# Macaron block (MoE FFN, attention, MoE FFN) on one core: GpSimd applies the gates of two experts, q and k are staged doubled, the first score heads stand among the last V units

## The diff under test

What it does, part by part:

1. **Gates.** For the first two experts VectorE's `back` only adds b2 (`tensor_scalar`) and no longer waits for `gb`. GpSimd multiplies by the gates in SBUF: 4 multiplications on `acc`, 4 on `ysc`. `back(0,0)` and `back(0,1)` stand ahead of the copy to `gT`.
2. **Staging.** Each part of a unit is written twice, so that a pair of heads lies in memory as its tile needs it: 4 DMAs of 256 KB for a unit. A pair is fetched in 2 DMAs of 512 KB.
3. **Attention, its start.** q and k units 8 to 15 stand in twos with two V units, 8 V units remain behind them, and the first score heads run among the last four. V units from 16 on are copied by ScalarE and VectorE in turns. The normalisation is ordered anew among them.
4. **Last expert of an FFN.** `back_pe(0)` stands ahead of `output(5)`, `back_pe(1)` ahead of `output(6)`; VectorE's `back(4)` stands ahead of `front(6)`.
5. **Kernel start and tables.** Four matmuls on zeros ahead of the first wait of TensorE; ScalarE's first activation is a gelu; one exp and one gelu on a single column stand ahead of the attention and of the second FFN.

```diff
-        qkd = nc.dram_tensor("qk_parts", [2, 2, H, KD, TOK], F32, kind="Internal").ap()
+        qkd = nc.dram_tensor("qk_parts", [2, H, KD, 4, TOK], F32, kind="Internal").ap()
...
-                pe.wait_ge(n.lo, g - 1)
+                pe.wait_ge(n.lo, g if n.k == 1 else g - 1)
...
-            with sp.Fori(0, E // 2 - 1) as i:
+            def refill(i):
...
-                    sp.wait_ge(F.scaled, i * 8 + (S0 + 4 * (u + 1)))
+                    if isinstance(i, int):
+                        sp.wait_ge(F.gated, (GR + 1, 2 * GR)[u])
+                    else:
+                        sp.wait_ge(F.scaled, i * 8 + (S0 + 4 * (u + 1)))
                     load_gates(sp, F, i * 2 + (u + 2), u)
+
+            refill(0)
+            with sp.Fori(1, E // 2 - 1) as i:
+                refill(i)
...
-                    if s == 2 * GR - 2:
-                        back_pe(pe, F.after, 0)
+                    if s >= 2 * GR - 3:
+                        back_pe(pe, F.after, s - 2 * GR + 3)
                     output(i, s)
-                back_pe(pe, F.after, 1)
                 output(i, 2 * GR - 1)
...
+            def gate_first(tt):
+                if tt == 0:
+                    pool.wait_ge(F.gb[0], 16)
+                pool.wait_ge(F.scaled, S0 + tt + 1)
+                a = acc[:, tt * 512:(tt + 1) * 512]
+                nc.gpsimd.tensor_tensor(a, a, gb[:, 0, tt * 512:(tt + 1) * 512], ALU.mult).then_inc(F.gated, 1)
+
+            def gate_second(s):
+                tt = s % GR
+                if tt == 0:
+                    pool.wait_ge(F.gb[1], 16)
+                pool.wait_ge(F.scaled, S0 + s + 1)
+                y = ysc[:, s % 2, :]
+                nc.gpsimd.tensor_tensor(y, y, gb[:, 1, tt * 512:(tt + 1) * 512], ALU.mult).then_inc(F.gated, 1)
+
             def first():
                 pool.wait_ge(F.whi, 2)
                 low_weights(F, 1)
-                pool.wait_ge(F.scaled, S0 + 3)
                 weights(0, 2)
-                for s in range(GR, 2 * GR):
+                gate_first(0)
+                pool.wait_ge(F.gated, 1)
+                gate_second(4)
+                pool.wait_ge(F.gated, 2)
+                add(0, 4)
+                for tt in range(1, GR):
+                    gate_first(tt)
+                for s in range(GR + 1, 2 * GR):
+                    gate_second(s)
+                    pool.wait_ge(F.gated, s + 1)
                     add(0, s)
                     weights(0, s)
                 if F.f == 0:
...
 
             def back(i, s):
                 u, tt = s // GR, s % GR
+                dve.wait_ge(F.y, i * 8 + (s + 1 + Y0))
+                if isinstance(i, int) and i == 0:
+                    into = acc[:, tt * 512:(tt + 1) * 512] if s < GR else ysc[:, s % 2, :]
+                    if s >= GR + 2:
+                        dve.wait_ge(F.acc, s + A0 - 1 - GR)
+                    nc.vector.tensor_scalar(into, bank(Y_BANKS[s % 4]), b2_sb[:, u:u + 1], None,
+                                            ALU.add).then_inc(F.scaled, 1)
+                    return
                 if tt == 0:
                     dve.wait_ge(F.gb[u], i * 16 + 16)
-                dve.wait_ge(F.y, i * 8 + (s + 1 + Y0))
-                if isinstance(i, int) and i == 0 and s < GR:
-                    into = acc[:, tt * 512:(tt + 1) * 512]
-                else:
-                    into = ysc[:, s % 2, :]
-                    if not (isinstance(i, int) and i == 0 and s < GR + 2):
-                        dve.wait_ge(F.acc, i * 8 + (s + A0 - 1 - GR))
-                nc.vector.scalar_tensor_tensor(into, bank(Y_BANKS[s % 4]), b2_sb[:, bass.ds(i * 2 + u, 1)],
+                dve.wait_ge(F.acc, i * 8 + (s + A0 - 1 - GR))
+                nc.vector.scalar_tensor_tensor(ysc[:, s % 2, :], bank(Y_BANKS[s % 4]), b2_sb[:, bass.ds(i * 2 + u, 1)],
                                                gb[:, u, tt * 512:(tt + 1) * 512], ALU.add,
                                                ALU.mult).then_inc(F.scaled, 1)
 
...
+                back(0, 0)
+                back(0, 1)
                 dve.wait_ge(F.gT, 1)
                 nc.vector.tensor_copy(gT[:, :], bank(5)[:, P:2 * P]).then_inc(F.gTs, 1)
-                for s in range(2 * GR):
-                    if s > 0:
-                        front(0, s + SKEW)
+                front(0, 4)
+                for s in range(2, 2 * GR):
+                    front(0, s + SKEW)
                     back(0, s)
...
+                back(i, 4)
                 front(i, 6)
-                back(i, 4)
+                residual_dve(dve, m, 0)
                 back(i, 5)
+                if m.k == 1:
+                    statistics_dve(dve, m, 0)
                 dve.wait_ge(F.y, i * 8 + (6 + Y0))
                 chunks(i, 7, (0, 1))
-                residual_dve(dve, m, 0)
+                if m.k == 1:
+                    scaled_dve(dve, m, 0)
                 chunks(i, 7, (2, 3))
+                back(i, 6)
                 if m.k == 1:
-                    statistics_dve(dve, m, 0)
-                    back(i, 6)
-                    scaled_dve(dve, m, 0)
+                    residual_dve(dve, m, 1)
                     back(i, 7)
-                    residual_dve(dve, m, 1)
                     low_dve(dve, m, 0)
                     statistics_dve(dve, m, 1)
                 else:
-                    back(i, 6)
+                    residual_dve(dve, m, 1)
                     back(i, 7)
-                    for g in range(1, GR):
-                        residual_dve(dve, m, g)
+                    residual_dve(dve, m, 2)
+                    residual_dve(dve, m, 3)
...
-        PAIR_DMAS = 16
+        PAIR_DMAS = 2
+        ST = 4 * 16
...
+        def value_bank(unit):
+            return (7, 2, 6)[unit % 3] if unit < VA else (6, 7)[unit % 2]
...
-                for hh in range(2):
-                    for block in range(4):
-                        rows = slice(hh * 64 + block * KD, hh * 64 + (block + 1) * KD)
-                        q_part = qkd[0, block // 2, 2 * p + hh, :, cols]
-                        k_part = qkd[1, block % 2, 2 * p + hh, :, cols]
-                        sp.dma_start(qs[rows, u, :].bitcast(F32), q_part).then_inc(s_pair[u], 16)
-                        sp.dma_start(ks[rows, u, :].bitcast(F32), k_part).then_inc(s_pair[u], 16)
+                for what, tile in enumerate((qs, ks)):
+                    rows = qkd[what, 2 * p:2 * p + 2, :, :, cols].rearrange("h k j n -> (h k j) n")
+                    sp.dma_start(tile[:, u, :].bitcast(F32), rows).then_inc(s_pair[u], 16)
...
+                heads = slice(hg * 8, hg * 8 + 8)
                 for part, st in enumerate((sthi, stlo)):
-                    dst = qkd[what, part, rows, :, g * 512:(g + 1) * 512].rearrange("h k n -> (h k) n")
-                    sp.dma_start(dst, st[:, n % 4, :].bitcast(F32)).then_inc(s_st[n % 4], 16)
+                    for copy in range(2):
+                        block = (2 * part + copy, 2 * copy + part)[what]
+                        dst = qkd[what, heads, :, block, g * 512:(g + 1) * 512].rearrange("h k n -> (h k) n")
+                        sp.dma_start(dst, st[:, n % 4, :].bitcast(F32)).then_inc(s_st[n % 4], 16)
...
+                if half == 0 and t % TPG == 0:
+                    pe.wait_ge(n.lo, t // TPG + 1)
+                if 3 <= unit < VA:
+                    pe.wait_ge(s_va, unit - 2)
+                elif VA <= unit < VA + 2:
+                    pe.wait_ge(s_va, unit - 1)
+                elif unit >= VA + 2 and unit % 2 == 0:
+                    pe.wait_ge(s_va, VA + (unit - VA) // 2)
+                elif unit >= VA + 2:
+                    pe.wait_ge(s_vd, (unit - VA - 1) // 2)
+                w = slice(half * 512, (half + 1) * 512)
+                cols = slice(t * P, (t + 1) * P)
...
-            scores([0])
-            scores([1, 2])
+            queries(0)
+            back_pe(pe, n, 3)
+            values(0)
+            values(1)
+            for u in range(1, 8):
+                queries(u)
+                values(2 * u)
+                values(2 * u + 1)
+                if u in (1, 3, 5):
+                    forward_pe(pe, n, (u + 1) // 2)
+            for u in range(8, len(UNITS), 2):
+                queries(u)
+                queries(u + 1)
+                values(u + 8)
+                values(u + 9)
+            for unit in range(24, 28):
+                values(unit)
+            pe.wait_ge(n.res, GR)
+            scores([0, 1])
+            values(28)
+            values(29)
+            pe.wait_ge(s_qklo, len(UNITS))
+            scores([2])
+            values(30)
+            values(31)
             scores([3, 4])
+            pe.wait_ge(s_va, VA + (VALL - VA) // 2)
+            pe.wait_ge(s_vd, (VALL - VA) // 2)
+            pe.wait_ge(s_wo, 16)
...
+            nc.scalar.activation(warm[:, 1:2], mhalf[:, 0:1], ACT.Exp)
             high_act(act, norms[1], 0)
...
+            def high_part(n):
```

(63 more changed lines are left out.)

75 lines of the change are left out of this document (42 added, 33 removed).

## The computation

```python
x = x + 0.5 * ffn(layernorm(x))     # x: 2 x 1024 x 128, so 2048 tokens
x = x + attention(layernorm(x))     # 16 heads, key 16, value 64
x = x + 0.5 * ffn(layernorm(x))

def attention(x):
    q, k, v = einsum('bnd,hkd->bnhk', x, wq), ..., ...
    sim = einsum('bnkh,bmhk->bnhm', q, k)
    attn = softmax(sim * 0.25, axis=1)
    return einsum('bnhv,dhv->bnd', einsum('bnhm,bmhv->bnhv', attn, v), wo)

def ffn(x):                          # 8 experts, the best 2 of them weighted
    probs = softmax(x @ Wr + br);  vals, idx = top_k(probs, 2)
    for e in range(8):
        we = sum(vals / (sum(vals) + eps) * (idx == e))
        acc += we[:, None] * (gelu(x @ W1[e] + b1[e]) @ W2[e] + b2[e])
    return acc / (sum of we + eps)
```

## Where the time went without the edit

| | before |
|---|---|
| median of 3 runs | 831.8 us (830.87 to 832.42) |
| profiled execution | 831.21 us, span 829.4 us |
| TensorE busy | 782.1 us, 94% of the span |
| VectorE, ScalarE, GpSimd busy | 672.9, 623.5, 182.1 us |
| mean granted TensorE clock | 0.985 |

### Profiler output for the unedited kernel

The page is one execution under the profiler, slowest core; times in us unless marked ns, Lnnn a source line. Parts: engine busy times, 40 slices in busy tenths (PEclk is TensorE's granted clock), DMA queues, the critical chain, the costliest instruction groups (busy, mean ns, idle before and its releaser), DMA issues.

```text
span 829.4 us, 11972 instructions
## 1 busy us (share of the span) xinstructions
PE 782.1 (94%) x3618; PEld 468.8 (57%) x3618; DVE 672.9 (81%) x1344; ACT 623.5 (75%) x1025; POOL 182.1 (22%) x247
## 2 busy tenths in 40 slices
PE   5979999999796999999999999999999879999997
PEld 4658888888583233333333333333359668888885
DVE  5757888879835899999999888888866678888886
ACT  4847777776376899999998888888855657776763
POOL 3102533333300111111111111211122013333333
PEclk9989999999998999999999999999999999999999
DMA  5041212110159222221232111222000040212111
GB/s 169 1 155 51 102 51 101 51 51 1 51 194 260 51 55 52 52 51 52 77 77 52 34 47 30 44 52 51 1 2 1 21 158 33 98 51 101 51 51 51
DMA packets 28486, 54.67 MB, mean 66 GB/s; under 512 B 8336, under 2 KB 13840, under 8 KB 26384
## 3 DMA queue, kind: packets, MB, share of 16 engines
q1 hardware_dynamic: 28432, 54.01, 22.2%
HBM read 44.42 MB, written 9.57 MB: 65 GB/s over the span
## 4 chain that ended last, share of the span: by engine, by line
PE 85%; DVE 6%; DMA 3%; ACT 2%; issue 1%; SPq 1%; POOL 1%; POOLq 0%; DVEq 0%; ACTq 0%
PE ps L864 28%; PE ps L850 10%; PE ps L350 7%; PE ps L352 7%; PE ps L351 7%; PE ps L361 6%; PE ps L362 6%; PE ps L363 6%; PE ps L871 4%; DVE hlo L595 2%; DMA gb<-gates 1%; PE ps L332 1%; DVE hhi L591 1%; DVE xn L226 1%; PE ps L188 1%
## 5 line engine op out<-in xcount | busy, mean ns | idle before, releaser
L962 DVE TENSOR_SCALAR_CACHE_REDUCE ef<-ps 128x1024 f32<-128x1024 f32 x256 | 308.5, 1215 | 26.7 <-PE ps L850 19.2
L921 ACT ACTIVATE ef<-ef,nmax 128x1024 f32<-128x1024 f32 x256 | 294.0, 1149 | 29.5 <-DVE ef L962 21.8
L864 PE MATMUL ps<-ef,vs 128*64 128x512 f32 x1024 | 251.2, 609 | 3.9 <-DVE xt L980 3.8
L428 ACT ACTIVATE ps<-ps,b_sb 128x512 f32<-128x512 f32 x256 | 168.9, 662 | 104.5 <-PE ps L352 102.5
L595 DVE TENSOR_TENSOR hlo<-ps,hhi 128x512 fp32r<-128x512 f32 x256 | 165.5, 686 | 4.6 <-ACT ps L428 0.5
L864 PEld LDWEIGHTS ps<-ef,vs 128*64 128x64 f32 x1024 | 62.4, 136 | 121.8 <-issue 111.0
L591 DVE CAST hhi<-ps 128x512 fp32r<-128x512 f32 x128 | 87.6, 685 | 52.6 <-ACT ps L428 52.6
L1006 POOL TENSOR_TENSOR vs<-V,rsum 128x128 f32<-128x128 f32 x128 | 51.1, 399 | 333.9 <-DVE rsum L968 333.9
L350 PE MATMUL ps<-xhi,w1lo 128*128 128x512 f32 x256 | 105.2, 411 | 14.3 <-DVE hlo L595 14.2
L474 POOL TENSOR_TENSOR acc<-acc,ysc 128x512 f32<-128x512 f32 x56 | 71.9, 1286 | 189.7 <-DVE ysc L616 189.7
L351 PE MATMUL ps<-xlo,w1hi 128*128 128x512 f32 x256 | 103.1, 403 | 0.0
(11 more groups left out here) (85 smaller groups left out, 650.3 us busy)
## 6 DMA issues: line engine op xcount, KB each, us to landing
gb<-gates SPq DMA_DIRECT2D x16, 1024.0 KB, 4.7
qs<-qk_parts SPq DMA_DIRECT2D x128, 64.0 KB, 2.8
ks<-qk_parts SPq DMA_DIRECT2D x128, 64.0 KB, 3.0
w1raw<-in_w SPq DMA_DIRECT2D x16, 256.0 KB, 4.9
w2raw<-in_w SPq DMA_DIRECT2D x16, 256.0 KB, 5.3
qk_parts<-sthi SPq DMA_DIRECT2D x16, 256.0 KB, 2.6
qk_parts<-stlo SPq DMA_DIRECT2D x16, 256.0 KB, 3.3
xt<-in_x SPq DMA_DIRECT2D x4, 256.0 KB, 4.0
```

The costliest lines, as they stand in the source:

```text
L428: nc.scalar.activation(bank(mc), bank(mc), ACT.Gelu, bias=b1_sb[:, u, mc:mc + 1]).then_inc(F.gelu, 1)
L864: last = nc.tensor.matmul(bank(6 + half)[x * VD:(x + 1) * VD, :], vs[:, t % VRING, x * VD:(x + 1) * VD], ef[:, (2 * t + x) % ERING, half * ...
L921: nc.scalar.activation(ef[:, c, :], ef[:, c, :], ACT.Exp, scale=-1.0, bias=nmax[:, c:c + 1], accum_out=esum[:, c:c + 1]).then_inc(s_exp, 1)
L962: nc.vector.tensor_scalar(ef[:, c, :], bank(slot_bank(u), 2), -1.0, None, ALU.mult, ALU.min, accum_out=nmax[:, c:c + 1]).then_inc(s_max, 1)
```

## Timing with the edit

The kernel now needs 1.4% less time.

The changed kernel takes **820.2 us** (median of 4 runs, 818.7 to 821.0) against 832.1 for the kernel before in the same session (830.9 to 832.7): ratio 0.9857, 95% interval 0.9838 to 0.9876. It is 11.9 us faster; 14.6 were forecast, and the time lies in the range. The profiled execution went from a span of 829.4 to 818.1 us, so 11.3 us are to be found in the two traces.

What follows compares the result with a forecast made beforehand. TensorE was taken to hold 85% of the chain of waits, with a hole at the gates in each FFN. Terms -8.4 - 7.0 - 3.0 + 1.8 + 2.0 = -14.6 us gave 817 us; range 811 to 822.

Steps and rivals of the forecast that it cites:

- kernel start: Start: warm TensorE and early table bring VectorE's first `front` from 18.78 to 15.7; 3.0 us less taken.
- gates, first FFN: First FFN: TensorE's hole after `output(0,3)`, caused by the gates' round trip through memory, goes; 8.4 us less.
- last expert of the first FFN and start of attention: First FFN's 1.85 us wait counted with attention's start, where doubled bytes outweigh an earlier `stlo`: +2.0 us.
- gates, second FFN: Second FFN: the same hole, 5.40 us idle on TensorE, goes; 7.0 us less.
- last expert, second FFN: Second FFN's end: TensorE waits 1.85 us before the transposes for GpSimd's add; +1.8 us.
- its lower bound: Kernel start: gain of only 1 us if TensorE is at half clock by 13 us and its last chunk sets the pace.
- the hole: Between 40 and 60 us: TensorE idle 5.44 us while VectorE waits for `gb`; the second FFN has 5.40 us.
- ScalarE's late weights: First FFN: expert 2's weights arrive some 1.5 us late for ScalarE; cost to TensorE 0, at most 0.7 us each.
- High part 15: Start of attention: waits for unit 11, put at 258 less the 11 us gained before; it ran at 258.92 before.
- The price of a unit: Start of attention: a unit's 1.05 MB of doubled writes takes 2.7 us at 393 GB/s.
- the 11 us: Gain ahead of the attention, to be taken off the forecast's times at its start.
- the first `stlo`: Start of attention: now ahead of two residuals and statistics, so 3.8 us sooner than 221.70.

Runs made afterwards that it cites:

- experiment 3: The changed kernel with the staging of the kernel before alone (2 writes a unit, 16 transfers a pair): 815.1 us, ratio 0.9803.
- experiment 10: The changed kernel with parts written once, 5 transfers a pair, the second FFN's last expert as before and the first pair fetched earlier: 803.2 us, ratio 0.9657.
- experiment 11: The kernel of experiment 10 with 7 instead of 4 matmuls ahead of the input: 804.4 us, ratio 0.9663.
- experiment 9: The changed kernel with 7 instead of 4 matmuls ahead of the input: 820.8 us, ratio 0.9862.
- experiment 5: The kernel before with the gates of the first two experts on GpSimd alone: 817.8 us, ratio 0.9822.
- experiment 6: The changed kernel with transposes and residuals of the second FFN's last expert where the kernel before has them: 818.2 us, ratio 0.9823.
- experiment 7: The changed kernel with transposes and residuals of the first FFN's last expert where the kernel before has them: 821.6 us, ratio 0.9857.
- experiment 1: The changed kernel with each part of q and k written once and doubled when read, 6 transfers a pair: 895.5 us, ratio 1.075.
- experiment 8: The changed kernel without the matmuls ahead of the input: 822.4 us, ratio 0.9888.

## Looking back

### Why the prediction was right, and what was mis-sized

The side, the mechanisms and the range were right. The sum was 3.3 us too large against the trace.

| term | forecast | traces |
|---|---|---|
| kernel start | -3.0 | -1.67 (mean of seven traces -1.5) |
| gates, first FFN | -8.4 | -8.0 |
| last expert of the first FFN and start of attention | +2.0 | +3.0 |
| gates, second FFN | -7.0 | -6.3 |
| last expert, second FFN | +1.8 | +1.65 |
| sum | -14.6 | -11.3 |

The -8.0 is the difference of TensorE's place ahead of the last expert's transposes (198.46 and 188.76, so -9.70) less the start; the -6.3 is found in the same way.

- **Kernel start: a term of the wrong size.** The first `front` was put at 15.7 and all behind it taken as no faster; it came at 16.18, and the parts after it then waited for TensorE's chunks at half clock. The prediction had this case as its lower bound ("1 if TensorE is at half clock again by 13 us and its last chunk sets the pace"), but put 3.0 into the sum, the value for a clock that holds. Where it holds far enough (experiments 3, 10 and 11, with the first `front` at 15.66, 15.54 and 15.77), the copy comes 2.9 to 3.0 us sooner than before, as forecast. Otherwise the clock falls at a different point from run to run, ahead of the logits, in them or behind them, the input lands at different times, and 0 to 2.9 us are gained. Why the clock falls stays open: the rows show TensorE busy around the fall (2.00 of 2.00 us from 11 to 13), and of the two traces in which matmuls fill the idle 2.64 us it fell in one (experiment 9) and held in the other. The Trainium skill (TensorE: Matmul & The Clock Gate, "The HAM clock gate") states that activity releases the half clock; the traces agree (logits of 2.72 us for 3.58) and add that it didn't last to the end of `hidden(0,0)` in eight traces of nine.
- **Gates: right, each a little large.** Nothing took the hole's place: no idle above 1 us, ScalarE's late weights cost 0.3 us, and VectorE never waited for GpSimd in the first pass. In the second FFN experiment 5 finds 6.8 us; the 0.5 that the changed kernel lacks are 0.26 us of idleness at 668.21 and the rest of the new last expert.
- **Last experts: right.** 1.82 and 1.81 us for a forecast 1.85. In the second FFN the whole is lost (2.1 us by the medians of experiment 6). In the first FFN the wait costs nothing, as the prediction had it, and the order gains 0.3 us (experiment 7).
- **Start of attention: right mechanism, wrong size.** Bytes were named as what matters, and they do: 63.31 us against 58.50 with single writes. High part 15 was put at 258 - 11 = 247 and ran at 250.0. Two of the three us were lost ahead of the pair: units 0 to 7 had landed at 233.1, not at 242 - 11 = 231. Of these 0.7 are the 11 us, which were 10.3 at the first query, and 0.6 the first `stlo`, which came 3.2 us sooner than that alone would bring it (208.24) and not 3.8; the rest stays open. The term was too small: +2.0 for a measured +3.0. The price of a unit, 2.7 us, was right (2.6). At full clock, as the prediction had it, TensorE went through the first product step in 1.94 us; where it doesn't, the loss is 1.4 to 2.6 us larger.
- **What no term of the sum contained.** Up to the third product step all parts but the gates cancel: the changed kernel is there at 267.99, the one with the gates alone at 268.02. The start and the new order gain, and the doubled writes eat it. With single writes, few transfers, an earlier first fetch and the second FFN's end left alone, the same order and start bring the kernel 14.6 us below the gates alone (803.2 against 817.8). The order and the start can't be parted from each other by these runs.

### What to carry to other kernels

When a change bundles several edits, cost each alone, and build the one that carries the sum by itself: here one edit took 14.4 us off and the other four together put 2.4 back. Before trading transfers for bytes, look at the DMA share of the stretch: at a share of 1.0 each byte costs its time, and issue time on an idle queue costs less than it seems. Copies can be made by the read, if the outermost dimension of both sides is long. A wait for "all have landed" should name only what the next transfer reads.

### What was not expected of the hardware

- Rows of 2 KB were written at 201 GB/s with 8 heads outermost and a DMA share of 0.53 (experiment 1); with 128 rows outermost and twice the bytes the share was 1.00 and the rate 370 (changed kernel, the same window).
- While only writes of units were under way the DMA engines moved 400 GB/s (244 to 256 us). The Trainium skill (DMA: Bandwidth & Descriptors, "Specifications") gives about 358 as HBM's limit for a core; with one core at work the row lies 12% above it.
- The new start is less steady than the old: seven traces with 4 added matmuls and the early table spread over 2.9 us, four with the start of before over 0.3. That the matmuls do it isn't shown, since a single trace has the early table without them.
- The clock column can read 1.00 over matmuls at half pace, as long as the clock hasn't yet fallen in the trace: the kernel before and experiment 8 show 1.00 from 6 to 22 us, with matmuls 0.43 us apart.
